# A key tile with a Gelu takes the next values and four maxima pairs, all in the maxima's own banks

## The chip, the cores and the metric

The kernel runs on all eight cores of one Trainium2 chip. Every core computes 512 of the 4096 tokens and reads the others only for keys and values, so the cores run the same program on shifted data and never wait for one another. The metric is the device time in microseconds of the slowest core. A core has a TensorE (PE, matrix products; its weight loads are listed as PEld), a VectorE (DVE), a ScalarE (ACT), a GpSimd (POOL) and a SyncE (SP), each with its own queue of instructions, worked off in order. Engines wait for one another by semaphores, which count up.

## The reference

The input x is 4096 tokens of 256 values. It is normalised, and the result is x plus an attention branch plus a two-layer branch of local attention and gated feed-forward:

```python
xn = _layernorm(x, axis=-1)
x = x + attn(xn) + ffn(xn)
# attn: 16 heads of 16 over all 4096 tokens
dots = einsum('bhid,bhjd->bhij', q, k) * DIM ** (-0.5)
out = einsum('bhij,bhjd->bhid', softmax(dots, axis=-1), v)
# ffn: two layers on the same xn, each with local attention and then
a, g = split(h @ w1 + b1, 2, axis=-1)
h = a * gelu(g, approximate=False)
x = x + h @ w2 + b2
```

The local attention has 8 heads of 64 and looks at a window of 128 tokens and the one before it.

## The kernel before, in words

After a start that builds queries, keys and values, the kernel goes through five phases of 32 slots. A slot is one key tile: 128 keys against the core's 512 queries, for a group of four heads. Slot p/t is key tile t of phase p. Phase p (1 to 4) does the attention of head group p-1: per slot four score products (`scores`, L791), four exponentials on ScalarE (`exp`, L1151) and the product with the values of the tile two behind it (`values`, L803). Beside them phases 0 to 3 find the largest score of every query for the *next* head group, so that its exponentials do not overflow: 64 maxima pairs per phase, each two matrix products of TensorE (`max_scores`, L767) into two banks of PSUM and one reduction of them by VectorE (`max_reduced`, L1429).

The third stream of work is the two-layer branch, cut into steps (t, r) for tiles t of two windows. One table deals the steps out over the slots, mostly one to a slot, and each step has four quarters that stand at fixed places in a slot's code. Five of the tiles have a feed-forward, and so a step with a Gelu: the slots 0/12, 1/6, 2/5, 3/25 and 4/27. A Gelu is two activations with a table load ahead of them and another behind them (L1230 to L1232), which stand on ScalarE's queue between a slot's second and third exponential. The next slot holds the first feed-forward products (`mlp_out`, L970) and, on VectorE, the gate products (`gated`, L1565), three ahead of the slot's first reduction and three behind it. Slots 1/6 and 3/25 also begin the next tile: a transpose (L836) and a projection (`project`, L855).

Each engine's order is written out by hand in loops over the slots. On TensorE a slot is: scores 0 and 1, a maxima pair, values, scores 2 and 3, a pair, the step's third quarter, a pair if there is a third, the last quarter. The scores have one pair of banks, and a score waits until the exponential two before it has read its bank. The maxima have the other pair. How many pairs a slot takes is set by `maxima_by_work`: two as a rule, three in some slots that have other work. Where there are three, the third goes into the banks of the scores, after waiting for all exponentials of its slot (`a_exp`), and the two pairs of banks change their parts for the slots behind (`swapped`). Every other pair waits until VectorE has reduced all pairs ahead of it (`v_mx`), its banks being theirs.

Of the kernel before, what the change touches and what calls it, by code (L numbers as in the profile page):

```python
# [39 lines left out]
NK = N // P  # L40
# [9 lines left out]
MAXP = HG * QW * NC // 2  # L50
# [53 lines left out]
def fed(t):  # L104
    return modes(t)[1] == FULL
# [119 lines left out]
    return r in (0, 1, 3, 4) or 0 <= k - 1 < len(units(t)) or (fed(t) and z in (0, 3, 4, 5, 7, 8))  # L225


def maxima_by_work(phase):

    first = 0 if phase == 1 else 1  # L230
    here = [steps_in_slot(phase * NK + jt) for jt in range(NK)]
    n = [2 if first <= jt < 28 else 0 for jt in range(NK)]
    for jt in range(first, 28):
        if any(fed(t) and r - after_units(t) in (1, 2) for t, r in here[jt]):
            n[jt] = 1
    room = [jt for jt in range(1, 28) if n[jt] == 2 and any(roomy(t, r) for t, r in here[jt])]
    more = MAXP - sum(n)
    for k in range(more):
        n[room[(2 * k + 1) * len(room) // (2 * more)]] += 1
    assert sum(n) == MAXP and max(n) == 3 and n.count(3) % 2 == 0  # L240
    return n


# [21 lines left out]
def swapped(phase, jt):  # L265

    return 1 <= phase < NHG and sum(n == 3 for n in max_of_slots(phase)[:jt]) % 2 == 1


def slot_of_max(phase, i):  # L270
# [26 lines left out]
def build(nc, a, out):  # L297
    ctx = ExitStack()
    with ctx:
# [164 lines left out]
        def max_bank(phase, i):  # L464

            if phase == 0:
                return S0 if i < EARLY or (i - EARLY) % 2 else M0
            jt, at = slot_of_max(phase, i)
            return S0 if swapped(phase, jt) != (at == 2) else M0

        def score_bank(hg, jt, h):

# [254 lines left out]
        def _(pe):  # L727
# [16 lines left out]
            def max_scores(hg, i):  # L744
                hp, w, ch = max_part(hg, i)
                bank = max_bank(hg, i)
                if hg == 0:
                    after(pe, v_mx, i if i < EARLY else i - 1)
                else:
                    jt, at = slot_of_max(hg, i)  # L750
                    if at == 2:
                        pe.wait_ge(a_exp, ((hg - 1) * NK + jt + 1) * HG)
                    else:
                        pe.wait_ge(v_mx, hg * MAXP + i)
                    if i == 0:
                        pe.wait_ge(v_mp, 4 * hg)
                        after(pe, v_o, hg - 1)
# [309 lines left out]
            for s in range(SLOTS):  # L1067
# [9 lines left out]
                if phase:  # L1077
# [1 line left out]
                    scores(hg, jt, 1)  # L1079
                    take(local_steps, [0])  # L1080
                    maxima_taken(1)
                    if jt >= 2:
                        values(hg, jt - 2)
                    take(local_steps, [1])
                    scores(hg, jt, 2)
                    scores(hg, jt, 3)
                    maxima_taken(1)
                    take(local_steps, [2])
                    maxima_taken(1)
                    take(local_steps, [3])  # L1090
                else:
# [699 lines left out]
```

## Time and profile before

| | us |
|---|---|
| median of 3 runs (lowest, highest) | 849.67 (849.15, 851.56) |
| the profiled execution, its own time | 848.26 |
| its span on the slowest core, core 5 | 846.5 |
| spans of all cores | 843.0 to 846.5 |

| engine | busy us, share of the span |
|---|---|
| PE | 736.0, 87% |
| PEld | 311.7, 37% |
| DVE | 510.7, 60% |
| ACT | 479.1, 57% |
| POOL | 155.3, 18% |

The span is from the first to the last instruction of a core; the device time is a little longer. Busy shares overlap, and a matrix product's end is modelled, so a product that follows another begins a little before the printed end of the first. The distance between two starts is what a product costs the queue. PEclk is the granted clock of TensorE as a share of 2.4 GHz; it has two levels, 1.00 (2.4 GHz) and 0.50 (1.2 GHz). In a timeline row the bracket at the end says how long the engine had been idle and which instruction released it.

### The profile page before, as it was taken

Reading aid. Unit: us, or ns where it says so; the run is one execution under the profiler, and the core shown is the slowest. Engines: PE = TensorE matmul, PEld = TensorE weight load, DVE = VectorE, ACT = ScalarE, POOL = GpSimd, SP = SyncE. Lnnn points to the kernel's source line nnn. Section 1 sums busy time; section 2 is a strip of 40 time slices with the busy share of each in tenths; the row PEclk is TensorE's granted clock in tenths of the full one; section 3 lists DMA queues with packets and bytes.
Section 4 is the critical chain, followed back from the end, with each engine's and each line's share of the span. In section 5 each row is a group of like instructions: output and inputs, shape, how many; then the busy total and the mean of one; then the engine's idle time right before and its main releaser. Section 6 shows DMA issues by size and latency. Waiting matters only on the chain.

```text
span 846.5 us, 10967 instructions; the slowest of 8 cores (843.0 to 846.5 us)
## 1 busy us (share of the span) xinstructions
PE 736.0 (87%) x3882; PEld 311.7 (37%) x3882; DVE 510.7 (60%) x846; ACT 479.1 (57%) x986; POOL 155.3 (18%) x172
## 2 busy tenths in 40 slices
PE   4897978785969898999879888899998999999987
PEld 2464545432435322333423223233333332233433
DVE  6665758878954668775464776658866553311201
ACT  1654633231535547776553565587765556898672
POOL 3012253023220024110002031242120020511000
PEclk9989989896898999999989999999999999999989
DMA  7787577302140302455413030670320202220000
GB/s 206 202 217 190 138 220 151 71 1 43 19 64 1 43 8 40 105 85 97 76 67 83 1 63 7 97 124 31 51 41 10 38 2 42 59 51 1 1 0 26
DMA packets 37085, 58.60 MB, mean 69 GB/s; under 512 B 6375, under 2 KB 25191, under 8 KB 35747
## 3 DMA queue, kind: packets, MB, share of 16 engines
q1 hardware_dynamic: 31798, 43.87, 26.3%
q0 software_dynamic: 2064, 10.88, 4.6%
q10 hardware_dynamic: 3168, 3.15, 1.5%
q8 instruction: 31, 0.51, 0.3%
q14 instruction: 24, 0.20, 0.1%
HBM read 46.03 MB, written 11.80 MB: 68 GB/s over the span
## 4 chain that ended last, share of the span: by engine, by line
PE 62%; DVE 17%; ACT 10%; issue 7%; POOL 2%; DMA 1%; SPq 0%; ACTq 0%; DVEq 0%; POOLq 0%
PE ps L803 13%; PE ps L791 11%; DVE maxima L1429 9%; PE ps L767 7%; PE ps L957 7%; PE ps L855 6%; ACT arena L1151 5%; PE ps L970 4%; PE ps L925 2%; PE ps L892 2%; PE ps L916 2%; DMA k_stage<-in_x 1%; PE ps L904 1%; PE ps L1032 1%; PE ps L888 1%
## 5 line engine op out<-in xcount | busy, mean ns | idle before, releaser
L1429 DVE TENSOR_REDUCE maxima<-ps 128x2 f32<-128x1024 f32 x256 | 311.2, 1222 | 142.2 <-PE ps L767 141.4
L1151 ACT ACTIVATE arena<-ps 128x512 f32<-128x512 f32 x512 | 276.3, 599 | 161.4 <-PE ps L791 159.9
L791 PE MATMUL ps<-q_stage,k_stage 99*128 99x512 bf16 x512 | 163.0, 392 | 19.1 <-ACT arena L1151 12.2
L803 PE MATMUL ps<-arena,v_stage 128*32 128x512 f32 x1024 | 139.7, 619 | 0.0
L767 PE MATMUL ps<-k_max,q_max 64*128 64x512 bf16 x512 | 102.7, 400 | 38.5 <-DVE maxima L1429 31.5
L791 PEld LDWEIGHTS ps<-q_stage,k_stage 99*128 99x128 bf16 x512 | 35.5, 97 | 173.5 <-ACT arena L1151 97.9
L855 PE MATMUL ps<-wqkv,xT 128*128 128x512 f32 x148 | 72.9, 617 | 7.9 <-ACT kT L1127 4.6
L767 PEld LDWEIGHTS ps<-k_max,q_max 64*128 64x128 bf16 x512 | 24.7, 94 | 130.5 <-DVE maxima L1429 86.9
L671 POOL TENSOR_TENSOR arena<-arena,tab 128x256 f32<-128x256 f32 x48 | 34.3, 743 | 207.3 <-issue 178.7
L705 POOL TENSOR_TENSOR e_sb<-e_sb,rsum 128x512 f32<-128x512 f32 x38 | 39.4, 1038 | 162.5 <-DVE rsum L1521 162.5
L957 PE MATMUL ps<-e_sb,w 128*128 128x256 f32 (+3 forms) x240 | 59.1, 388 | 2.7 <-ACT e_sb L1207 2.7
L957 PEld LDWEIGHTS ps<-e_sb,w 128*128 128x128 f32 (+1 forms) x240 | 41.0, 187 | 18.4 <-issue 6.6
L1025 PE MATMUL ps<-arena 128*128 128x512 f32 x72 | 37.5, 649 | 6.0 <-DVE arena L1417 3.0
L1184 ACT ACTIVATE e_sb<-ps,nmax 128x256 f32<-128x256 f32 x76 | 35.5, 478 | 10.0 <-DVE nmax L1515 9.6
L855 PEld LDWEIGHTS ps<-wqkv,xT 128*128 128x128 f32 x148 | 26.9, 193 | 34.1 <-issue 33.2
L1127 ACT ACTIVATE arena<-ps 128x1024 f32<-128x1024 f32 (+1 forms) x29 | 25.3, 880 | 21.0 <-PE ps L740 11.7
L657 POOL TENSOR_TENSOR arena<-arena,rn 128x512 f32<-128x512 f32 x13 | 14.0, 1075 | 120.0 <-DVE rn L1377 104.1
L1032 PE MATMUL ps<-arena 128*128 128x256 f32 x128 | 34.4, 417 | 0.2 <-ACT v_in L1127 0.2
L1515 DVE TENSOR_REDUCE nmax<-ps 128x2 f32<-128x512 f32 x38 | 25.9, 683 | 13.4 <-PE ps L892 13.4
L803 PEld LDWEIGHTS ps<-arena,v_stage 128*32 128x32 f32 x1024 | 20.3, 108 | 37.0 <-issue 23.1
L970 PE MATMUL ps<-w,arena 128*128 128x256 f32 (+3 forms) x120 | 33.2, 408 | 0.0
L1032 PEld LDWEIGHTS ps<-arena 128*128 128x128 f32 x128 | 26.9, 213 | 13.2 <-issue 6.8
(149 smaller groups left out, 742.1 us busy)
## 6 DMA issues: line engine op xcount, KB each, us to landing
k_stage<-k_parts SPq DMA_DIRECT2D x96, 128.0 KB, 5.2
k_parts<-k_stage SPq DMA_DIRECT2D x16, 384.0 KB, 5.7
k_max<-k_parts SPq DMA_DIRECT2D x48, 128.0 KB, 6.0
v_in<-v_tiles SPq DMA_DIRECT2D x16, 256.0 KB, 6.1
k_stage<-in_x ACTq DMA_DIRECT2D x6, 512.0 KB, 7.1
wqkv<-in_wqkv POOLq DMA_DIRECT2D x2, 1536.0 KB, 12.5
w<-in_w POOLq DMA_DIRECT2D x2, 1364.0 KB, 10.2
v_tiles<-v_in SPq DMA_DIRECT2D x4, 512.0 KB, 7.4
```

The lines of the kernel that those rows point to most:

```text
L705: g.tensor_tensor(e_sb[:, u % 2], e_sb[:, u % 2], rsum[:, u % 2].unsqueeze(2).to_broadcast([P, 2, ST]), ALU.mult).then_inc(g_en, 1)
L767: ins = mm(ps[:, bank + rg, :], q_max[r, hg % 2, hp, w * P:w * P + P], k_max[r, hp, ch * CQ:ch * CQ + CQ], start=True, stop=True)
L791: mm(ps[:, score_bank(hg, jt, h), :], k_stage[0:KALL, k % RING, h, at:at + P], q_stage[0:KALL, hg % 2, h, :], start=True, stop=True).then_ ...
L803: ins = mm(ps[VE * h:VE * h + VE, ACC, :], v_stage[:, k % 2, jt % KQT, VE * h:VE * h + VE], probs[:, e % PROBS, :], start=(jt == 0), stop= ...
L855: ins = mm(ps[:, F0 + b, :], (xT0, xT1)[kk][:, i * P:i * P + P], wqkv[:, kk, b * INNER:(b + 1) * INNER], start=(kk == 0), stop=(kk == 1))
L957: ins = mm(ps[0:k, F0 + (2 * p + j) % 3, (m % 2) * ST + lo:(m % 2) * ST + ST], w1[:, kk, at:at + k], hT[:, kk, lo:], start=(kk == 0), stop ...
L970: ins = mm(ps[lo:P, F2, w * D:w * D + D], uT[0:k, m, w * P + lo:w * P + P], w2[0:k, m, :], start=(m == 0), stop=(m == MT - 1))
L1025: ins = mm(ps[:, split_bank(s), :], wT[:, kk, at:at + P], xnT[:, c % 2, kk, :], start=(kk == 0), stop=(kk == 1))
L1032: ins = mm(ps[:, V_BANK, (w % 2) * D:(w % 2) * D + D], xnT[:, c % 2, kk, w * P:w * P + P], wT[:, kk, 2 * D:3 * D], start=(kk == 0), stop=( ...
L1151: nc.scalar.activation(probs[:, e % PROBS, :], ps[:, score_bank(hg, jt, h), :], ACT.Exp).then_inc(a_exp, 1)
L1184: ins = nc.scalar.activation(e_sb[:, u % 2, j, :], ps[:, F0 + j, 0:ST], ACT.Exp, bias=nmax[:, u % 2, j:j + 1], accum_out=esum[:, u % 2, j: ...
L1429: v.tensor_reduce(maxima[:].rearrange("p (r x) c -> p r x c", r=2)[:, :, hp * QW + w, ch:ch + 1], ps[:, bank:bank + 2, :], AX.X, ALU.max). ...
```

## The change

It changes four things in slots with a Gelu in phases 1 to 3, and one of them in phase 4. `gelu_here` names these slots.

1. The slot takes four maxima pairs where slots 1/6 and 3/25 took two and slot 2/5 took three.
2. The third pair of such a slot no longer goes into the banks of the scores, and the banks do not change their parts behind it. The fourth goes the same way: all four use the maxima's own pair of banks, each waiting for the reduction of the one before (`in_score_banks`).
3. The values of the next key tile in line (`values(hg, jt - 1)`) move from the next slot into this one, behind the step's third quarter. This holds in phase 4 too, where there are no maxima.
4. The other slots of the phase give up two pairs (phases 1 and 3) or one (phase 2), and the formula that picks the slots with three is spread anew over the smaller number. Slots with three pairs, before and after (a 4 marks the Gelu's slot):

| phase | three pairs before | three pairs after | four |
|---|---|---|---|
| 1 | 2 4 7 8 11 18 20 23 24 27 | 2 4 8 11 19 22 24 27 | 6 |
| 2 | 1 2 5 6 8 9 10 22 24 26 | 1 4 6 8 10 18 22 26 | 5 |
| 3 | 4 5 8 9 11 12 16 20 22 23 26 27 | 4 6 8 9 12 13 20 22 23 27 | 25 |

Each phase still has 64 pairs. Phase 0 and the start are as they were, and the orders of ScalarE, GpSimd and SyncE do not change at all.

```diff
--- before.py
+++ after.py
@@ -225,6 +225,11 @@
     return r in (0, 1, 3, 4) or 0 <= k - 1 < len(units(t)) or (fed(t) and z in (0, 3, 4, 5, 7, 8))
 
 
+def gelu_here(s):
+
+    return any(fed(t) and r == after_units(t) + 6 for t, r in steps_in_slot(s))
+
+
 def maxima_by_work(phase):
 
     first = 0 if phase == 1 else 1
@@ -233,11 +238,13 @@
     for jt in range(first, 28):
         if any(fed(t) and r - after_units(t) in (1, 2) for t, r in here[jt]):
             n[jt] = 1
+        if gelu_here(phase * NK + jt):
+            n[jt] = 4
     room = [jt for jt in range(1, 28) if n[jt] == 2 and any(roomy(t, r) for t, r in here[jt])]
     more = MAXP - sum(n)
     for k in range(more):
         n[room[(2 * k + 1) * len(room) // (2 * more)]] += 1
-    assert sum(n) == MAXP and max(n) == 3 and n.count(3) % 2 == 0
+    assert sum(n) == MAXP and max(n) == 4 and n.count(3) % 2 == 0
     return n
 
 
@@ -265,6 +272,11 @@
 def swapped(phase, jt):
 
     return 1 <= phase < NHG and sum(n == 3 for n in max_of_slots(phase)[:jt]) % 2 == 1
+
+
+def in_score_banks(phase, jt, at):
+
+    return at == 2 and max_of_slots(phase)[jt] == 3
 
 
 def slot_of_max(phase, i):
@@ -466,7 +478,7 @@
             if phase == 0:
                 return S0 if i < EARLY or (i - EARLY) % 2 else M0
             jt, at = slot_of_max(phase, i)
-            return S0 if swapped(phase, jt) != (at == 2) else M0
+            return S0 if swapped(phase, jt) != in_score_banks(phase, jt, at) else M0
 
         def score_bank(hg, jt, h):
 
@@ -748,7 +760,7 @@
                     after(pe, v_mx, i if i < EARLY else i - 1)
                 else:
                     jt, at = slot_of_max(hg, i)
-                    if at == 2:
+                    if in_score_banks(hg, jt, at):
                         pe.wait_ge(a_exp, ((hg - 1) * NK + jt + 1) * HG)
                     else:
                         pe.wait_ge(v_mx, hg * MAXP + i)
@@ -1079,13 +1091,15 @@
                     scores(hg, jt, 1)
                     take(local_steps, [0])
                     maxima_taken(1)
-                    if jt >= 2:
+                    if jt >= 2 and not gelu_here(s - 1):
                         values(hg, jt - 2)
                     take(local_steps, [1])
                     scores(hg, jt, 2)
                     scores(hg, jt, 3)
                     maxima_taken(1)
                     take(local_steps, [2])
+                    if gelu_here(s):
+                        values(hg, jt - 1)
                     maxima_taken(1)
                     take(local_steps, [3])
                 else:
```

In the orders below the changed kernel's lines stand 12 higher on TensorE (L779 for L767, L803 for L791, L815 for L803, L867 for L855, L982 for L970) and 14 higher on VectorE (L1443 for L1429, L1579 for L1565).

TensorE, phase 1, from the projection in the Gelu's slot 1/6 to the last feed-forward product of slot 1/7, before: L791 is scores, L767 maxima, L803 values, L970 `mlp_out`.

```order
L855 MATMUL ps<-wqkv,xT 128x512 x2
L791 MATMUL ps<-q_stage,k_stage 128x512 x2
L767 MATMUL ps<-k_max,q_max 128x512 x2
L803 MATMUL ps<-arena,v_stage 32x512 x4
L791 MATMUL ps<-q_stage,k_stage 128x512 x2
L767 MATMUL ps<-k_max,q_max 128x512 x2
L970 MATMUL ps<-w,arena 128x256 x3
L855 MATMUL ps<-wqkv,xT 128x512 x2
L767 MATMUL ps<-k_max,q_max 128x512 x2
L970 MATMUL ps<-w,arena 128x256 x3
```

The same stretch of the changed kernel:

```order
L867 MATMUL ps<-wqkv,xT 128x512 x2
L815 MATMUL ps<-arena,v_stage 32x512 x4
L779 MATMUL ps<-k_max,q_max 128x512 x4
L803 MATMUL ps<-q_stage,k_stage 128x512 x2
L779 MATMUL ps<-k_max,q_max 128x512 x2
L803 MATMUL ps<-q_stage,k_stage 128x512 x2
L779 MATMUL ps<-k_max,q_max 128x512 x2
L982 MATMUL ps<-w,arena 128x256 x3
L867 MATMUL ps<-wqkv,xT 128x512 x2
L982 MATMUL ps<-w,arena 128x256 x3
```

The values have moved ahead of the next slot's scores with two maxima pairs (x4) behind them, slot 1/7 has lost its values and its third pair, and in it the two maxima pairs now stand with only scores between them.

VectorE, phase 1, from slot 1/5 to slot 1/7, before: L1573 is a residual sum, L1479 to L1483 are the copies of the next tile's tokens.

```order
L1573 TENSOR_TENSOR hn<-x,b 128x512
L1429 TENSOR_REDUCE maxima<-ps 128x2 x3
L1479 COPY xT<-xT 128x1
L1482 COPY xT<-ps 128x256
L1483 COPY xT<-ps 128x256
L1429 TENSOR_REDUCE maxima<-ps 128x2
L1565 TENSOR_TENSOR arena<-arena 128x256 x3
L1429 TENSOR_REDUCE maxima<-ps 128x2
L1565 TENSOR_TENSOR arena<-arena 128x256 x2
L1565 TENSOR_TENSOR arena<-arena 42x256
```

And after:

```order
L1587 TENSOR_TENSOR hn<-x,b 128x512
L1443 TENSOR_REDUCE maxima<-ps 128x2 x3
L1493 COPY xT<-xT 128x1
L1496 COPY xT<-ps 128x256
L1497 COPY xT<-ps 128x256
L1443 TENSOR_REDUCE maxima<-ps 128x2 x3
L1579 TENSOR_TENSOR arena<-arena 128x256 x3
L1443 TENSOR_REDUCE maxima<-ps 128x2
L1579 TENSOR_TENSOR arena<-arena 128x256 x2
L1579 TENSOR_TENSOR arena<-arena 42x256
```

Two more reductions stand between the copies of the tokens and the first three gate products; one of the slot's later ones is gone behind these rows.

TensorE with its waits, phase 2, from the values of slot 2/5, the Gelu's, to the scores of slot 2/6, before:

```order
L803 MATMUL ps<-arena,v_stage 32x512 [waits a_exp]
L803 MATMUL ps<-arena,v_stage 32x512 x3
L791 MATMUL ps<-q_stage,k_stage 128x512 [waits a_exp] x2
L767 MATMUL ps<-k_max,q_max 128x512 [waits v_mx]
L767 MATMUL ps<-k_max,q_max 128x512
L767 MATMUL ps<-k_max,q_max 128x512 [waits a_exp]
L767 MATMUL ps<-k_max,q_max 128x512
L791 MATMUL ps<-q_stage,k_stage 128x512 [waits a_exp,v_mx]
L791 MATMUL ps<-q_stage,k_stage 128x512 [waits a_exp]
```

And after, from the scores of slot 2/5 on:

```order
L803 MATMUL ps<-q_stage,k_stage 128x512 [waits a_exp] x2
L779 MATMUL ps<-k_max,q_max 128x512 [waits v_mx]
L779 MATMUL ps<-k_max,q_max 128x512
L815 MATMUL ps<-arena,v_stage 32x512 [waits a_exp]
L815 MATMUL ps<-arena,v_stage 32x512 x3
L779 MATMUL ps<-k_max,q_max 128x512 [waits v_mx]
L779 MATMUL ps<-k_max,q_max 128x512
L779 MATMUL ps<-k_max,q_max 128x512 [waits v_mx]
L779 MATMUL ps<-k_max,q_max 128x512
L803 MATMUL ps<-q_stage,k_stage 128x512 [waits a_exp] x2
```

The pair that waited for the exponentials (`a_exp`) is gone; values and two pairs that wait for reductions (`v_mx`) stand in its place, and the next scores wait for the exponentials alone.

## Rows read from the trace of the kernel before

**Rows 1.** Page, part 1: busy time, share of the span, instructions of each engine

```profile
PE 736.0 (87%) x3882; PEld 311.7 (37%) x3882; DVE 510.7 (60%) x846; ACT 479.1 (57%) x986; POOL 155.3 (18%) x172
```

**Rows 2.** Timeline, TensorE, phase 1: start us, duration us, instruction, [idle <-releaser]

```profile
277.59 0.39 PE L767 MATMUL ps<-k_max,q_max 64*128 64x512 bf16 x2 [0.79 <-DVE maxima L1429]
...
283.85 1.95 PE L855 MATMUL ps<-wqkv,xT 128*128 128x512 f32 x4 [0.36 <-issue]
286.44 0.88 PE L791 MATMUL ps<-q_stage,k_stage 99*128 99x512 bf16 x2 [0.64 <-ACT arena L1151]
287.25 0.39 PE L767 MATMUL ps<-k_max,q_max 64*128 64x512 bf16 x2
287.57 1.06 PE L803 MATMUL ps<-arena,v_stage 128*32 128x512 f32 x8
288.57 0.61 PE L791 MATMUL ps<-q_stage,k_stage 99*128 99x512 bf16 x2
289.11 0.39 PE L767 MATMUL ps<-k_max,q_max 64*128 64x512 bf16 x2
289.43 1.56 PE L970 MATMUL ps<-w,arena 128*128 128x256 f32 x6
290.83 1.88 PE L855 MATMUL ps<-wqkv,xT 128*128 128x512 f32 x4
292.64 0.39 PE L767 MATMUL ps<-k_max,q_max 64*128 64x512 bf16 x2
292.96 1.76 PE L970 MATMUL ps<-w,arena 128*128 128x256 f32 x6
294.65 0.60 PE L791 MATMUL ps<-q_stage,k_stage 99*128 99x512 bf16 x2
```

**Rows 3.** Timeline, VectorE, the same stretch of phase 1

```profile
276.31 1.23 DVE L1429 TENSOR_REDUCE maxima<-ps 128x2 f32<-128x1024 f32 x1 [1.15 <-PE ps L767]
...
283.67 1.22 DVE L1429 TENSOR_REDUCE maxima<-ps 128x2 f32<-128x1024 f32 x1
284.80 1.08 DVE L1565 TENSOR_TENSOR arena<-arena 128x256 f32<-128x256 f32 x3
287.69 1.23 DVE L1429 TENSOR_REDUCE maxima<-ps 128x2 f32<-128x1024 f32 x1 [1.80 <-PE ps L767]
288.83 1.08 DVE L1565 TENSOR_TENSOR arena<-arena 128x256 f32<-128x256 f32 x3
```

**Rows 4.** Timeline, ScalarE, the exponentials behind the Gelu of phase 1

```profile
285.81 2.15 ACT L1151 ACTIVATE arena<-ps 128x512 f32<-128x512 f32 x4
```

**Rows 5.** Timeline, VectorE and TensorE, phase 2 around its Gelu

```profile
436.02 1.22 DVE L1429 TENSOR_REDUCE maxima<-ps 128x2 f32<-128x1024 f32 x1
...
439.32 0.44 PE L767 MATMUL ps<-k_max,q_max 64*128 64x512 bf16 x2 [3.44 <-ACT arena L1151]
...
439.69 1.04 PE L791 MATMUL ps<-q_stage,k_stage 99*128 99x512 bf16 x2
...
450.87 0.61 PE L791 MATMUL ps<-q_stage,k_stage 99*128 99x512 bf16 x2
```

**Rows 6.** Windows: us, then busy us (instructions) of PE, PEld, DVE, ACT, POOL; PEclk; DMA

```profile
193.70:197.10 3.40, 0.39 (x2) 0.10 (x2) 3.13 (x12) 0.04 (x1) 1.01 (x2) 1.00 0.00 0
197.20:203.00 5.80, 3.23 (x12) 1.29 (x13) 4.56 (x5) 0.00 (x0) 5.54 (x6) 0.50 0.00 0
439.60:446.30 6.70, 6.34 (x21) 1.80 (x20) 5.55 (x9) 2.17 (x4) 0.00 (x0) 0.50 0.01 2
695.60:698.90 3.30, 2.37 (x14) 0.60 (x14) 1.84 (x3) 2.13 (x4) 3.30 (x4) 1.00 0.00 0
699.00:702.30 3.30, 3.04 (x11) 0.30 (x8) 2.42 (x3) 1.78 (x4) 0.02 (x1) 0.50 0.00 0
```

**Rows 7.** Timeline, TensorE, the first scores behind the Gelu of phase 3

```profile
683.04 0.88 PE L791 MATMUL ps<-q_stage,k_stage 99*128 99x512 bf16 x2 [0.64 <-ACT arena L1151]
```

**Rows 8.** Timeline, TensorE, the first scores behind the Gelu of phase 4

```profile
819.30 2.07 PE L791 MATMUL ps<-q_stage,k_stage 99*128 99x512 bf16 x4 [3.27 <-ACT arena L1151]
```

## The prediction

> **What bounds the kernel now.** I read the page first, then the timeline of TensorE slot by slot, then VectorE's in the same stretches, then windows for the granted clock. On the page the reader sees that TensorE is busy for 87% of the span and VectorE for 60% [rows 1]: phases 1 to 4 are TensorE working through its own order, and a slot is lengthened where TensorE stops. So I look at what TensorE waits for on both sides of each Gelu.
>
> In phase 1 the Gelu holds ScalarE until 285.81, when the exponentials go on [rows 4]. TensorE works through its projection, which ends at 285.80, and then stands for 0.64 us until the scores of slot 1/7 may start [rows 2]. That is all that this Gelu costs it; from 286.44 to 294.65 nothing in the rows carries a wait. Phase 3 has the same 0.64 [rows 7]. In phase 2 it is otherwise. Slot 2/5 has no projection to put over the Gelu, and its third pair waits for the exponentials: TensorE stands for 3.44 us, until 439.32 [rows 5]. The granted clock then reads 0.50 from 439.6 to 446.3, with TensorE busy for 6.34 of these 6.7 us [rows 6]. Slot 2/6 lasts from 439.69 to 450.87, 11.18 us; slot 1/7, with products of the same kinds and number at the full clock, lasts 8.21.
>
> **What a maxima pair costs.** On TensorE's queue a pair takes 0.32 us (292.64 to 292.96) [rows 2]. The loop around its banks is longer. The reduction begins 0.44 us after the pair (287.25 to 287.69), lasts 1.23, and TensorE resumes 0.05 after its end (276.31 + 1.23 = 277.54, next pair at 277.59) [rows 2, 3]. So two pairs in the same banks stand at least 0.44 + 1.23 + 0.05 = 1.72 us apart. In a plain slot other work lies between them: values cost 1.00 (287.57 to 288.57) and scores 0.54 (288.57 to 289.11). The change puts two pairs side by side, and takes the values out from between the next two.
>
> **Slots 1/6 and 1/7, step by step.** Nothing is moved until TensorE's projection ends at 285.80. Then:
> - Values 37 start at 285.80 and cost 1.00; third pair at 286.80, its reduction from 287.24 to 288.47.
> - Fourth pair: after the third's reduction, at 288.52, a wait of 1.4 us. Its reduction lasts from 288.96 to 290.19.
> - Scores of 1/7: at 288.84, over at 289.38. Their exponentials are no hindrance, since ScalarE is free of the Gelu since 285.81.
> - First pair of 1/7: after the fourth's reduction, at 290.24, a wait of 0.9. Scores 2 and 3 follow, to 291.10. The values that used to stand here are gone.
> - On VectorE three gate products (1.08 [rows 3]) stand ahead of this pair's reduction. Before, they ran at 284.80, while TensorE stood at the Gelu. Now the two added reductions are ahead of them, so they run from 290.19 to 291.27, and the reduction from 291.27 to 292.50.
> - Second pair of 1/7: at 292.55, a wait of 1.4 to 1.5.
> - From there the queue costs 0.32 + 1.40 (first `mlp_out`, 289.43 to 290.83) + 1.81 (projection, to 292.64) + 1.69 (second `mlp_out`, 292.96 to 294.65) = 5.22 us, without the third pair that 1/7 gave up. Slot 1/8 starts at 297.77.
>
> Before, it started at 294.65. So these two slots take 3.1 us more, of which 0.3 is one more pair; the old wait of 0.64 is paid back with three waits of some 3.7 us together. Slots 3/25 and 3/26 have the same orders, and I put 3.1 us there too. Queued behind each waiting pair are the scores, and behind these ScalarE; ScalarE has time, so nothing more is added by it.
>
> **Slots 2/5 and 2/6.** Here the old wait goes. The second reduction ends at 436.02 + 1.22 = 437.24 [rows 5], with the values already done. Third pair at 437.29, reduced by 438.96; fourth at 439.01, reduced by 440.68; first pair of 2/6 at 440.73, with the gate products ahead of its reduction, which ends at 442.99; second pair at 443.04. Then 5.22 us as above and the 0.32 of the third pair, which 2/6 keeps: slot 2/7 starts at 448.58, against 450.87, a gain of 2.3 us at the full clock.
>
> **The clock.** The trace of before has no stretch with just these waits; its nearest rows give both ends. From 193.7 to 197.1, where TensorE does only maxima and waits for reductions, it is busy for 0.39 of 3.4 us, and the clock reads 0.50 from 197.2 on [rows 6]. Even from 695.6 to 698.9, busy for 2.37 of 3.3 us, the clock falls behind it, to 0.50 from 699.0 to 702.3. Between the third pair at 286.80 and the second pair of 1/7 at 292.55 the five pieces of work listed above add up to 0.32 + 0.32 + 0.54 + 0.32 + 0.54 = 2.0 us in 5.75, in between those two cases. I therefore expect the clock to fall at all three Gelus. A fall costs half of what TensorE is busy at the low level: 3.04/2 = 1.5 in the shorter of the two stretches and 6.34/2 = 3.2 in the longer. It costs nothing if the clock stays. I take the middle of the two measured, 2.3 us for each Gelu, and keep 0 and 3.2 as ends. In phase 2 the loss is already in the time before, and the 2.3 gained there is used up by it again: 0.
>
> The Trainium skill has two rules here, on the page "TensorE: Matmul & The Clock Gate". Its section "HAM oscillation — how this bites in real kernels" warns of a single long idle gap; the three new waits are each shorter than the 3.44 us of phase 2, so by it the clock stays up, and the time is that of the first rival below. Its section "A second HAM failure mode: psum-queue depth-cycling" says that short stops of TensorE between groups, while it goes round its PSUM banks, can bring the clock down as well. The stretch at 695.6 agrees with the second, and by that the forecast stands.
>
> **The other parts.** Outside the Gelu's two slots each phase has one third pair less, 3 x 0.32 = 1.0 us on TensorE's queue; with their waits for exponentials they could give back 2, and 0 where a wait is there anyway. In phase 4 the values move only from behind two scores to ahead of them, with the stop of 3.27 us [rows 8] behind both: 0, from the same work done before the same stop. Phase 0 is not touched. No transfer is moved, and ScalarE's and GpSimd's orders stay, so these cost nothing.
>
> **The sum.** 2 x (3.1 + 2.3) + 0 - 1.0 = 9.8 us. The profiled execution took 848.26, so its like would take 858.1. It lies 1.4 below the median of the runs, 849.67, from which I get 859.5.
>
> **Rivals.**
> - *The clock stays up.* The waits come as worked out, and phase 2 keeps its 2.3: 6.2 - 2.3 - 1.0 = +2.9, 852.6. For it speaks that no new wait is as long as the 3.44 us; against it the stretch at 695.6.
> - *Faster: the added work fills the Gelu and no more.* This holds if VectorE drains the pairs without stopping TensorE. For it speaks that VectorE stands idle for 1.80 us in this very stretch [rows 3]. Then 1/7 starts at 285.80 + 1.00 + 0.64 = 287.44 and lasts 8.21 - 1.32 = 6.89, to 294.33, a gain of 0.3, and so in phase 3. In phase 2 scores start when the second exponential behind the Gelu is done, some 439.3, and 6.9 of work follow, to 446.2: a gain of 4.7. With the 1.0 that is 6.3, a time of 843.4. It decides at the waits: where they cost more than 2.1 us per Gelu, clock included, nothing is left of it. I work them out at 3.7. Against it: VectorE's order, with the two reductions ahead of the gate products.
> - *No difference.* The clock stays up and the waits of phases 1 and 3 come to half: 3.1 - 2.3 - 1.0 = -0.2, 849.5. For this the gate products would have to run in the gap after 284.89; they stand behind the added reductions, so I hold it for unlikely.
> - *It does not do what it says.* For two of the five Gelus that is sure (phases 0 and 4), and counted above.
>
> **How the numbers follow.** Forecast 0.72, clock stays up 0.18, no difference 0.04, faster 0.06. What a measurement of this kernel can tell from no change is about 0.3%, 2.5 us; 852.6 is just outside. That gives slower 0.90, same 0.04, faster 0.06. The forecast's own range runs from 1.5 to 3.2 us for each fall of the clock, some 857 to 863. The whole range must take in the clock that stays, and runs from 852.5 to 863.
>
> **What would show it.** In the profile after: in 1/6 and 3/25 a fourth pair some 1.7 us after the third, released by a reduction; in 1/7 and 3/26 waits of 0.9 and 1.4 us at the pairs, and gate products that start after the fourth reduction; PEclk at 0.50 for some 3 to 7 us behind each of the two; in 2/5 no stop of over 3 us. The stretch from the projection of 1/6 to the scores of 1/8 (283.85 to 294.65) should grow from 10.8 us to some 16. The forecast is wrong if the second pair of 1/7 follows without a wait, or if the clock reads 1.00 through both stretches.

## The result, and the profile after

The changed kernel takes 856.25 us (median; the lowest run 854.47) against 849.77 for the one before (849.15 to 851.56), a ratio of 1.0066 with a 95% interval from 1.0052 to 1.0079. Two of its six runs, at 908 and 940 us, had one half of the chip at a much lower clock than the other; medians take in such runs, ratios leave them out. It is slower by about 5.6 us (4.4 to 6.7), where 9.8 was forecast. The sign is as predicted. The time lies in the whole range, 852.5 to 863, but just under the forecast's own part of it, some 857 to 863: it is the room left for a clock that stays up that takes it in. One term of the sum, the third pairs given up, lies outside its bounds. The kernels of the experiments below were run beside runs of the kernel before, and their ratios are against those.

The page shows little of it. First its row for the maxima products before, then after (busy us, mean ns of one, idle us ahead of them and what ended most of it):

```profile
L767 PE MATMUL ps<-k_max,q_max 64*128 64x512 bf16 x512 | 102.7, 400 | 38.5 <-DVE maxima L1429 31.5
```

```profile
PE 738.8 (87%) x3882; PEld 315.2 (37%) x3882; DVE 512.1 (60%) x846; ACT 479.2 (56%) x986; POOL 155.0 (18%) x172
L779 PE MATMUL ps<-k_max,q_max 64*128 64x512 bf16 x512 | 102.7, 400 | 44.5 <-DVE maxima L1443 40.0
```

As many products, as long, and TensorE idles 6 us more ahead of them, 8.5 us more of it released by VectorE's reductions. Its busy time grew by 2.8 us against [rows 1] with the same instructions: more of them ran at the lower clock.

To see where that happened, the kernel is divided at the first scores product of a slot. The table gives the time from that of one slot to that of a later one, the median of the eight cores of the profiled execution:

| stretch (slots) | before | after | difference |
|---|---|---|---|
| 1/6 and 1/7, a Gelu and the slot behind it | 14.66 | 19.03 | +4.37 |
| 1/8 to 1/17 | 47.52 | 48.26 | +0.74 |
| 1/18 to 1/31 | 62.67 | 61.57 | -1.10 |
| 2/0 to 2/4 | 27.14 | 26.18 | -0.96 |
| 2/5 and 2/6, a Gelu and the slot behind it | 18.87 | 18.08 | -0.79 |
| 2/7 to 2/31 | 111.95 | 110.57 | -1.38 |
| 3/0 to 3/24 | 113.80 | 113.60 | -0.20 |
| 3/25 and 3/26, a Gelu and the slot behind it | 14.66 | 20.00 | +5.34 |
| these stretches together | | | +6.0 |
| 1/0 to 1/5 | 34.56 | 34.61 | +0.05 |
| 3/27 to the end | 154.00 | 152.75 | -1.25 |
| 1/0 to the end, median of the whole | 600.37 | 605.06 | +4.7 |

In 3/27 to the end the change moves one group of values, and the two slots that it touches, 4/27 and 4/28, take 7.81 us together before and after. The 1.25 us lie in slots whose order is the same and whose time differs from core to core: the whole stretch takes 152.2 to 155.2 us before and 152.0 to 155.2 after, so they are not put down to the change. What is left is the start, 245.4 us before and 245.7 after, which the change does not touch. On single cores of the profiles taken for this document it lasts from 242.6 to 258.7 us. A whole time carries that, so the experiments are compared by stretches as well.

The timeline of TensorE after, phase 1, core 7 (the slowest), answers [rows 2]:

```profile
285.65 1.96 PE L867 MATMUL ps<-wqkv,xT 128*128 128x512 f32 x4 [0.36 <-issue]
287.53 1.07 PE L815 MATMUL ps<-arena,v_stage 128*32 128x512 f32 x8
288.53 0.39 PE L779 MATMUL ps<-k_max,q_max 64*128 64x512 bf16 x2
290.25 0.39 PE L779 MATMUL ps<-k_max,q_max 64*128 64x512 bf16 x2 [1.32 <-DVE maxima L1443]
290.57 0.60 PE L803 MATMUL ps<-q_stage,k_stage 99*128 99x512 bf16 x2
291.96 0.39 PE L779 MATMUL ps<-k_max,q_max 64*128 64x512 bf16 x2 [0.79 <-DVE maxima L1443]
292.28 0.61 PE L803 MATMUL ps<-q_stage,k_stage 99*128 99x512 bf16 x2
294.10 0.39 PE L779 MATMUL ps<-k_max,q_max 64*128 64x512 bf16 x2 [1.21 <-DVE maxima L1443]
294.42 2.93 PE L982 MATMUL ps<-w,arena 128*128 128x256 f32 x6
297.14 2.23 PE L867 MATMUL ps<-wqkv,xT 128*128 128x512 f32 x4
299.21 1.65 PE L982 MATMUL ps<-w,arena 128*128 128x256 f32 x6
300.80 0.60 PE L803 MATMUL ps<-q_stage,k_stage 99*128 99x512 bf16 x2
```

The stop of 0.64 us for the exponentials is gone. In its place stand three stops, each ended by a reduction: at the fourth pair (1.32), at the first pair of slot 1/7 (0.79) and at its second (1.21). From the third pair on, 288.53 to 290.25 and 290.25 to 291.96, the pairs stand 1.72 and 1.71 us apart, which is the loop of pair and reduction that the prediction put together from [rows 2, 3]. Behind the last stop the six feed-forward products take 2.93 us, against 1.56 before.

VectorE in the same stretch (answers [rows 3]):

```profile
288.96 1.23 DVE L1443 TENSOR_REDUCE maxima<-ps 128x2 f32<-128x1024 f32 x1 [2.28 <-PE ps L779]
290.68 1.23 DVE L1443 TENSOR_REDUCE maxima<-ps 128x2 f32<-128x1024 f32 x1 [0.49 <-PE ps L779]
291.82 1.09 DVE L1579 TENSOR_TENSOR arena<-arena 128x256 f32<-128x256 f32 x3
292.82 1.22 DVE L1443 TENSOR_REDUCE maxima<-ps 128x2 f32<-128x1024 f32 x1
```

The gate products have moved behind both added reductions, and the pair of 291.96 waits for them before it is reduced, from 292.82 on. VectorE's 2.28 us of idle time lie ahead of all this, while TensorE is at the projection and the values.

The windows after answer [rows 6]: phase 1 between the stops and behind them, and behind the Gelus of phases 2 and 3 (columns as there):

```profile
289.00:294.20 5.20, 1.96 (x10) 0.51 (x10) 4.71 (x7) 2.17 (x4) 0.00 (x0) 1.00 0.04 11
294.50:297.70 3.20, 3.20 (x7) 2.44 (x8) 1.67 (x3) 0.00 (x0) 0.00 (x0) 0.50 1.07 147
...
444.70:451.30 6.60, 6.04 (x14) 3.10 (x13) 4.09 (x8) 1.09 (x2) 0.00 (x0) 0.50 0.00 0
693.80:697.10 3.30, 3.30 (x8) 2.22 (x9) 1.91 (x4) 0.00 (x0) 0.00 (x0) 0.50 0.00 0
```

While it stops and goes, TensorE is busy for 1.96 of 5.2 us at the full clock, 2.4 GHz. Then the clock reads 0.50, 1.2 GHz, just where the dense work begins. It does so behind all three Gelus, as before it did behind the one of phase 2.

Phase 2 after, TensorE around its Gelu (answers [rows 5]):

```profile
439.64 1.07 PE L815 MATMUL ps<-arena,v_stage 128*32 128x512 f32 x8
441.14 0.39 PE L779 MATMUL ps<-k_max,q_max 64*128 64x512 bf16 x2 [0.44 <-DVE maxima L1443]
442.86 0.39 PE L779 MATMUL ps<-k_max,q_max 64*128 64x512 bf16 x2 [1.33 <-DVE maxima L1443]
...
444.58 0.61 PE L779 MATMUL ps<-k_max,q_max 64*128 64x512 bf16 x2 [0.79 <-DVE maxima L1443]
...
446.71 0.61 PE L779 MATMUL ps<-k_max,q_max 64*128 64x512 bf16 x2 [0.56 <-DVE maxima L1443]
```

The long stop of 3.44 us is broken up into four, which add up to 3.1. The clock is down again by the pair of 444.58 (0.61 us, where one at the full clock has 0.39).

### The profile page after: what moved, and what is told of

It reads as the page before. It is cut to its first block, busy times and chain, and to the rows that moved or that the text cites. A ratio compares the mean times of both kernels' runs of the same rounds, so it can differ in the third digit from the quotient of the medians.

```text
span 853.9 us, 10963 instructions; the slowest of 8 cores (849.1 to 853.9 us)
## 1 busy us (share of the span) xinstructions
PE 738.8 (87%) x3882; PEld 315.2 (37%) x3882; DVE 512.1 (60%) x846; ACT 479.2 (56%) x986; POOL 155.0 (18%) x172
## 4 chain that ended last, share of the span: by engine, by line
PE 61%; DVE 18%; issue 8%; ACT 8%; POOL 3%; DMA 2%; SPq 0%; ACTq 0%; DVEq 0%; POOLq 0%
PE ps L815 12%; PE ps L803 10%; DVE maxima L1443 9%; PE ps L779 7%; PE ps L969 7%; PE ps L867 6%; PE ps L982 4%; ACT arena L1165 3%; PE ps L937 2%; PE ps L904 2%; PE ps L928 2%; DMA k_stage<-in_x 2%; PE ps L916 1%; PE ps L1044 1%; PE ps L900 1%
## 5 line engine op out<-in xcount | busy, mean ns | idle before, releaser
L1443 DVE TENSOR_REDUCE maxima<-ps 128x2 f32<-128x1024 f32 x256 | 311.2, 1223 | 146.4 <-PE ps L779 145.6
L803 PE MATMUL ps<-q_stage,k_stage 99*128 99x512 bf16 x512 | 161.8, 390 | 17.7 <-ACT arena L1165 11.0
L779 PE MATMUL ps<-k_max,q_max 64*128 64x512 bf16 x512 | 102.7, 400 | 44.5 <-DVE maxima L1443 40.0
L815 PE MATMUL ps<-arena,v_stage 128*32 128x512 f32 x1024 | 138.0, 612 | 0.0
L803 PEld LDWEIGHTS ps<-q_stage,k_stage 99*128 99x128 bf16 x512 | 35.4, 97 | 166.6 <-ACT arena L1165 94.0
L867 PE MATMUL ps<-wqkv,xT 128*128 128x512 f32 x148 | 76.0, 639 | 7.8 <-ACT kT L1141 4.6
L779 PEld LDWEIGHTS ps<-k_max,q_max 64*128 64x128 bf16 x512 | 24.7, 94 | 137.3 <-DVE maxima L1443 96.2
L867 PEld LDWEIGHTS ps<-wqkv,xT 128*128 128x128 f32 x148 | 28.5, 204 | 36.0 <-issue 34.7
L982 PE MATMUL ps<-w,arena 128*128 128x256 f32 (+3 forms) x120 | 36.5, 441 | 0.0
L815 PEld LDWEIGHTS ps<-arena,v_stage 128*32 128x32 f32 x1024 | 20.2, 108 | 37.8 <-issue 24.2
```

The costliest lines, as they stand in the source:

```text
L779: ins = mm(ps[:, bank + rg, :], q_max[r, hg % 2, hp, w * P:w * P + P], k_max[r, hp, ch * CQ:ch * CQ + CQ], start=True, stop=True)
L803: mm(ps[:, score_bank(hg, jt, h), :], k_stage[0:KALL, k % RING, h, at:at + P], q_stage[0:KALL, hg % 2, h, :], start=True, stop=True).then_ ...
L815: ins = mm(ps[VE * h:VE * h + VE, ACC, :], v_stage[:, k % 2, jt % KQT, VE * h:VE * h + VE], probs[:, e % PROBS, :], start=(jt == 0), stop= ...
L867: ins = mm(ps[:, F0 + b, :], (xT0, xT1)[kk][:, i * P:i * P + P], wqkv[:, kk, b * INNER:(b + 1) * INNER], start=(kk == 0), stop=(kk == 1))
L982: ins = mm(ps[lo:P, F2, w * D:w * D + D], uT[0:k, m, w * P + lo:w * P + P], w2[0:k, m, :], start=(m == 0), stop=(m == MT - 1))
L1443: v.tensor_reduce(maxima[:].rearrange("p (r x) c -> p r x c", r=2)[:, :, hp * QW + w, ch:ch + 1], ps[:, bank:bank + 2, :], AX.X, ALU.max). ...
```

## The experiments

**The two halves of the change, each alone.** First theory: the stops come from the added pairs, and the moved values make them longer, because the values no longer stand between pairs of the next slot. Rival: the stops come from the values' new place alone. `values_stay` keeps four pairs and puts the values back:

```diff
-                    if jt >= 2 and not gelu_here(s - 1):
+                    if jt >= 2:
                         values(hg, jt - 2)
...
-                    if gelu_here(s):
-                        values(hg, jt - 1)
```

> The changed kernel with one part undone: the values stay in the slot behind the Gelu, at their old place between the two maxima pairs; the four pairs in their own banks remain. Theory (the pairs wait for one another's reductions, and values that have left the next slot no longer cover such a wait): slots 1/6 and 1/7 together lose 1.0 us against the changed kernel's 19.0, since 1.0 us of values goes back into the last wait; the same in 3/25 and 3/26; slots 2/5 and 2/6 keep their time within 0.5. Where the clock still falls, 854; where it now stays up, 851. Rival (the moved values alone cost the time, the pairs ride along): back to the time before, 850, less the 1.5 to 3 us that the other slots gained, so 847 to 848.

`pairs_stay` keeps the moved values and takes the pairs as before:

```diff
-        if gelu_here(phase * NK + jt):
-            n[jt] = 4
```

> The changed kernel with the other part undone: the plan of maxima pairs is that of the kernel before (two pairs in slots 1/6 and 3/25, three in 2/5 with the third in the scores' banks), and only the values move into the Gelu's slot. Theory: nothing is added that waits twice for a reduction, so slots 1/6 and 1/7 come to 14.7 us within 0.3, as before; in 2/5 the values fill 1.0 us of the 3.44 us stop, so 2/5 and 2/6 come to 17.8 or less instead of 18.9; the other slots as before. In all 848.7, or 847 if the clock stays up behind 2/5. Rival (the moved values cost the time): slower than before by 4 us or more, 854.

Measured: ratios 1.0007 (0.9982 to 1.0033) and 1.0015 (0.9981 to 1.0050), neither to be told from no change. By stretches they are. With the moved values alone, slots 1/6 and 1/7 take 14.54 us and 3/25 and 3/26 too, 0.12 less than before: there is no new stop. With the pairs alone they take 17.59 and 16.34 us. So the pairs make the stops, and the values' new place makes them longer. By how much, a core shows on which the clock stayed up. TensorE of `values_stay`, core 2, slot 3/26:

```profile
686.27 0.39 PE L779 MATMUL ps<-k_max,q_max 64*128 64x512 bf16 x2 [0.79 <-DVE maxima L1441]
686.59 1.06 PE L815 MATMUL ps<-arena,v_stage 128*32 128x512 f32 x8
687.59 0.60 PE L803 MATMUL ps<-q_stage,k_stage 99*128 99x512 bf16 x2
688.41 0.39 PE L779 MATMUL ps<-k_max,q_max 64*128 64x512 bf16 x2 [0.21 <-DVE maxima L1441]
688.73 1.56 PE L982 MATMUL ps<-w,arena 128*128 128x256 f32 x6
```

With the values back between the two pairs the second waits 0.21 us instead of 1.21: just the 1.00 that they cost on the queue, in a distance of the pairs that stays at 2.14 us. Here the feed-forward products behind last 1.56 us, at the full clock. In phase 1 of the same kernel they do not on any core (17.57 to 17.61 us), and in phase 3 not on two cores (17.55 and 17.61 against 16.34 on the six others).

In phase 2 the moved values alone cut the old stop, as TensorE of `pairs_stay` shows on core 2, where the same row had 3.44 [rows 5]:

```profile
437.86 0.61 PE L777 MATMUL ps<-k_max,q_max 64*128 64x512 bf16 x2 [2.44 <-ACT arena L1163]
```

Yet 2/5 and 2/6 still take 18.31 us (18.87 before; 17.8 or less was expected). The pair's 0.61 us show that on this core the clock was already down; on cores 0, 3, 4 and 6 it is down by the next pair, which lasts 0.61 there.

**The clock held up.** Theory: the falls are worth some 2 us in each of the three places, and come only from TensorE's having too little to do between its stops. Rival: the slots got longer by their stops alone, and the clock costs little. `clock_held` is the changed kernel with 13 products more at each of these Gelus, into a free bank; nothing reads them. They stand where TensorE would wait: 5 between the slot's third and fourth pair, 3 and 5 ahead of the two pairs of the next slot (`behind`):

```diff
+            def idle_products(n):
+
+                for _ in range(n):
+                    mm(ps[:, F2, :], identb[:], masks[:].rearrange("p b n -> p (b n)"), start=True, stop=True)
...
+                    if behind:
+                        idle_products(3)
                     maxima_taken(1)
...
+                    if behind:
+                        idle_products(5)
                     maxima_taken(1)
...
+                    if gelu_here(s) and phase < NHG:
+                        idle_products(5)
```

> The changed kernel with matrix products added that nothing reads: five ahead of the fourth pair of a Gelu's slot in phases 1 to 3, three ahead of the first and five ahead of the second pair of the next slot, each of 512 columns into a bank that is free there, about 0.2 us each, so that TensorE works where it would wait. It tells the price of the clock apart from that of the waits. Theory: the granted clock reads 1.00 through all three stretches, and their lengths are those of the waits alone: 1/6 and 1/7 17.8 us (19.0 in the changed kernel), 2/5 and 2/6 16.6 (17.8 to 18.5), 3/25 and 3/26 17.8 (19.0 to 20.3); with a second fall that some cores had behind 1/8 gone as well, 851.5 to 852.5 in all. Rival (the clock's level does not matter here, the waits set the time): 856, as the changed kernel.

Measured: ratio 1.0021 (0.9993 to 1.0048), and 17.34 us in phase 1, 16.18 in phase 2 and 17.34 in phase 3, on all eight cores within 0.04. TensorE and the window, phase 2, core 5:

```profile
444.72 0.39 PE L779 MATMUL ps<-k_max,q_max 64*128 64x512 bf16 x2 [0.44 <-DVE maxima L1455]
445.04 1.25 PE L786 MATMUL ps<-masks,identb 128*128 128x512 bf16 x5
446.43 0.39 PE L779 MATMUL ps<-k_max,q_max 64*128 64x512 bf16 x2
446.76 0.60 PE L808 MATMUL ps<-q_stage,k_stage 99*128 99x512 bf16 x2
447.20 0.81 PE L786 MATMUL ps<-masks,identb 128*128 128x512 bf16 x3
448.15 0.39 PE L779 MATMUL ps<-k_max,q_max 64*128 64x512 bf16 x2
...
450.60 1.56 PE L987 MATMUL ps<-w,arena 128*128 128x256 f32 x6
```

```profile
444.70:450.70 6.00, 5.58 (x26) 1.90 (x26) 5.06 (x8) 4.05 (x8) 0.00 (x0) 1.00 0.09 34
```

The pairs keep their distance of 1.71 and 1.72 us, the idle products fill what was a stop, and the clock reads 1.00 through it; in phases 1 and 3 the feed-forward products behind last 1.56 us on every core, at the full clock. This separates the two costs. The stops cost 17.34 - 14.66 = 2.7 us in phases 1 and 3 at the full clock. The falls cost 19.03 - 17.34 = 1.7, 18.08 - 16.18 = 1.9 and 20.00 - 17.34 = 2.7 us in phases 1, 2 and 3. Elsewhere the clock of `clock_held` still falls on some cores: 2/7 to 2/31 take some 112 us on five of them and 110.56 on three, which is part of why its whole time cannot be told from that of the kernel before, where 851.5 to 852.5 was expected.

**The gate products first.** On VectorE the three gate products stand ahead of the third pair's reduction again:

```diff
-                if quarter in (0, 1) and fed(t) and z == 7:
+                early = t in (2, 3, 5)
+                if quarter == 2 and fed(t) and z == 6 and early:
+                    for m in range(MT // 2):
+                        gated(t, m)
+                if quarter in (0, 1) and fed(t) and z == 7 and not (early and quarter == 0):
```

> The changed kernel with VectorE's order altered behind the three Gelus of phases 1 to 3: the first three gate products stand ahead of the third pair's reduction, in the time in which VectorE is idle, instead of behind the fourth's. Theory: the wait ahead of the second pair of the next slot falls from some 1.5 to 0.9 us, 0.6 us in each of the three places, 854.5 in all; the two other waits stay. Rival (the gate products have time anyway, the waits are of the pairs alone): 856, no change.

Measured: ratio 1.0040 (1.0017 to 1.0062); 1/6 and 1/7 take 18.61 us, 0.42 less than after, 3/25 and 3/26 19.61 (0.40 less), and 2/5 and 2/6 18.03 (0.05 less), where 0.6 was expected in each place. From 1/0 to the end nothing is left of it (606.0 us against 605.1 after): 1/8 to 1/17 take some 49.2 us on all eight cores. The order on VectorE is a small part of the loss; the loop of pair and reduction is the large one.

**The change in phase 2 alone.** `gelu_here` is limited to the slots of phase 2, where TensorE stood for 3.44 us anyway:

```diff
-    return any(fed(t) and r == after_units(t) + 6 for t, r in steps_in_slot(s))
+    return s // NK == 2 and any(fed(t) and r == after_units(t) + 6 for t, r in steps_in_slot(s))
```

> The change in one place alone: the four pairs, the moved values and the new spread of third pairs in phase 2; phases 1, 3 and 4 are those of the kernel before. Theory (the loss is all in 1/6 to 1/7 and 3/25 to 3/26, where a projection already covered the Gelu): 1/6 and 1/7 14.7 us and 3/25 and 3/26 14.7 us again, phase 2 keeps what the changed kernel has, 26.2 for 2/0 to 2/4 (27.1 before), 17.8 to 18.5 for 2/5 and 2/6 (18.9), 110.6 for 2/7 to 2/31 (111.9): 3.0 us faster than before, ratio 0.9965. Rival (four pairs in one pair of banks cost time wherever they stand): slower than before, 1.001 or more.

Measured: ratio 0.9980 (0.9939 to 1.0020). 1/6 to 1/7 and 3/25 to 3/26 are back at 14.66, 2/0 to 2/4 keep 26.18. 2/5 and 2/6 take 18.47, and 2/7 to 2/31 take 110.6 on three cores and 112.0 on the others. By stretches the loss behind the two other Gelus is gone. Of the 3.0 us that were expected, 1.3 show from 1/0 to the end (600.37 and 599.11), less than this measurement can tell, and the ratio alone does not exclude the rival's 1.001.

**The third pairs.** What other slots give up was forecast at 1.0 us and came to 3.6. The trace shows how. TensorE of before, core 5, from the third pair of slot 2/2 on:

```profile
420.99 0.39 PE L767 MATMUL ps<-k_max,q_max 64*128 64x512 bf16 x2
421.31 0.60 PE L791 MATMUL ps<-q_stage,k_stage 99*128 99x512 bf16 x2
422.71 0.39 PE L767 MATMUL ps<-k_max,q_max 64*128 64x512 bf16 x2 [0.79 <-DVE maxima L1429]
```

And after, core 7, where 2/2 has no third pair:

```profile
424.10 1.99 PE L969 MATMUL ps<-e_sb,w 128*128 128x256 f32 x8
425.93 0.60 PE L803 MATMUL ps<-q_stage,k_stage 99*128 99x512 bf16 x2
426.46 0.39 PE L779 MATMUL ps<-k_max,q_max 64*128 64x512 bf16 x2
```

The third pair took 0.42 from its own slot (6.69 to 6.27 us) and then made the next slot's first pair wait for its reduction, 0.86 with what hangs on it (3.79 to 2.93). So it cost 1.28 us where the next slot is short, and the same at 2/9 with 2/10 (1.28), 2/24 with 2/25 (1.25) and 3/16 with 3/17 (1.28). Where the next slot has much work of its own the wait is covered: 1/23 and 3/11 gave 0.22 each, and 1/20 with 1/21 gave 0.48. Where one was added, it cost 0.22 at 1/22 and 0.48 at 3/6 with 3/7, but 1.14 at 2/18, where it stood for 0.67 us until the exponentials of its own slot were done, and 1.13 at 3/13 with 3/14.

To test that a third's price is set by its place, `thirds_placed` is the kernel before with some thirds in other slots: in phase 1 from 18 and 20 to 19 and 22, in phase 2 from 2, 9 and 24 to 4, 20 and 21, in phase 3 from 16 to 6. Rival: a third costs its 0.32 wherever it stands.

```diff
+THIRDS = {1: (2, 4, 7, 8, 11, 19, 22, 23, 24, 27), 2: (1, 4, 5, 6, 8, 10, 20, 21, 22, 26), 3: (4, 5, 6, 8, 9, 11, 12, 20, 22, 23, 26, 27)}
```

> The kernel before with its Gelus untouched and as many third pairs as before, but some of them in other slots: 18 and 20 to 19 and 22 in phase 1, 2, 9 and 24 to 4, 20 and 21 in phase 2, 16 to 6 in phase 3. Theory (a third pair ahead of a short slot costs twice, 0.4 us in its own slot and 0.9 in the next, whose first pair waits for its reduction; ahead of a slot with other work it costs 0.2 to 0.4): 1/18 to 1/31 61.8 us (62.7 before), 2/0 to 2/4 26.2 (27.1), 2/7 to 2/31 110.3 (111.9), 3/0 to 3/24 113.0 (113.8): 4 us faster, ratio 0.995. Rival (a third pair costs its 0.32 us on TensorE wherever it stands, and their number decides): no difference, 1.000.

Measured: ratio 0.9998 (0.9964 to 1.0032); the start stretch of cores 0 and 1 was 257 and 255 us in its profile. By the times alone this is the rival's 1.000, where 0.995 was expected; by stretches it is not: 1/0 to the end take 597.0 us against 600.4. In detail: 1/18 to 1/31 61.79 (62.67 before), 2/0 to 2/4 26.18 (27.14), 3/0 to 3/24 112.98 on four cores (113.77 on the shortest before), and 2/5 and 2/6 18.04 (18.87). But 2/7 to 2/31 stayed at 111.91: 2/9 and 2/10 gave 1.28 and 2/24 and 2/25 1.25, and the thirds at 2/20 and 2/21 lengthened slots 2/20 to 2/22 by 1.03, 0.42 and 1.04. There the expectation missed. It is not the first pair of a next slot that stands here; core 2 shows two other stops:

```profile
508.87 0.39 PE L778 MATMUL ps<-k_max,q_max 64*128 64x512 bf16 x2 [0.64 <-ACT arena L1162]
517.13 0.63 PE L847 MATMUL ps<-mats,x_state 128*128 128x128 f32 x4 [1.32 <-DVE x L1542]
```

The first is the third pair of 2/20, which waits for the exponentials of its own slot. The second is the transpose in 2/22, which waits for a residual sum of VectorE; before, it waited 0.29 us. On VectorE that sum now begins at 516.46, behind the reduction of 2/21's third pair (515.32 to 516.55). So a third's price is set by its place, but the first pair of the next slot is only one of the places where it is paid.

**Both put together.** `both` takes the change in phase 2 only, and a table of thirds picked by the prices above for the pairs that are left:

```diff
+THIRDS = {1: (2, 3, 7, 8, 19, 20, 22, 23, 24, 25), 2: (1, 4, 6, 8, 10, 20, 21, 22), 3: (4, 5, 6, 8, 9, 11, 12, 20, 22, 23, 26, 27)}
```

> The change in phase 2 alone, together with third pairs placed by hand: 2 3 7 8 19 20 22 23 24 25 in phase 1, 1 4 6 8 10 20 21 22 in phase 2, 4 5 6 8 9 11 12 20 22 23 26 27 in phase 3. Theory: 1/0 to 1/5 33.7 us (34.6 before), 1/18 to 1/31 61.5, phase 2 26.2 + 18 + 109.5, 3/0 to 3/24 113.0: 6 us faster than before, ratio 0.993. Rival (thirds cost the same everywhere): no better than the kernel with phase 2 alone, 0.9965.

`both_held` adds idle products to that: 5, 3 and 5 around the Gelu of phase 2, 13 in slot 4/28 behind the last Gelu, and 10 ahead of a transpose in slot 1/1. Nothing reads them.

```diff
+                if t == 2:
+                    idle_products(10)
...
+                    if s == (NHG + 1) * NK - 4:
+                        pe.wait_ge(a_gb, FFN0[NT] * MT)
+                        idle_products(13)
```

> The kernel just before, with matrix products added that nothing reads, into a bank free at the time, so that TensorE works where it would stand: 5, 3 and 5 around the Gelu of phase 2, 13 where it waits for the Gelu of phase 4, and 10 ahead of the transpose of 1/1, which waits for VectorE. Theory (half of what TensorE does at the low clock is lost, and the clock stays up if it works on): 2/5 and 2/6 16.2 us instead of 18, 1/0 to 1/5 2 us shorter, 4/28 to the end 2 us shorter: 6 us faster than the kernel without them, 12 faster than before, ratio 0.986. Rival (the clock's falls are hidden by other waits, or added products only use up time): no faster than the kernel without them, 0.993 or more.

Measured: `both` 843.74 us against 850.69, ratio 0.9936 (0.9905 to 0.9968); `both_held` 845.10, ratio 0.9905 (0.9867 to 0.9943). Both beat the kernel before, and so the changed one; which of the two is faster the intervals do not tell (the twelve runs of `both_held` lie between 838 and 850 us). Of `both_held` 0.986 was expected, a larger gain than was measured. From slot 1/0 to the end, the median over the cores is 600.37 us before, 594.03 for `both` and 588.29 for `both_held`. The latter has 31.63 us in 1/0 to 1/5 (34.56 before), 16.18 in 2/5 and 2/6 and 23.61 from 4/29 on (25.59), and gives 1.1 back in 1/8 to 1/17 against `both` (47.64 and 46.59). On two cores of its profile the start lasted 258 to 259 us, so its time shows less than its stretches.

## Why the prediction came out as it did

- *The stops behind the Gelus: right.* Forecast 1.4, 0.9 and 1.4 to 1.5 us, measured 1.32, 0.79 and 1.21; 3.1 us per Gelu at the full clock, measured 2.7. The loop of 1.72 us came out to the hundredth. The third stop is 0.2 shorter since the gate products cost VectorE 1.00 (291.82 to 292.82) instead of 1.08 and begin 0.09 ahead of the printed end of the reduction. One reading is off without consequence: when the gate products ran at 284.80, TensorE was at its projection (283.85 to 285.80) and did not stand.
- *The clock falls at all three Gelus: right, and its price roughly.* Forecast 2.3 each, measured 1.7, 1.9 and 2.7, on all eight cores. The section "A second HAM failure mode: psum-queue depth-cycling" of the Trainium skill's page "TensorE: Matmul & The Clock Gate" tells of short stops between groups of products that bring the clock down. The trace agrees: on core 7 no stop between the third pair of 1/6 and the fall was longer than 1.32 us. Some luck was in it. The row at 695.6, which the prediction leaned on, is one core's: behind the same stops of 3/27 (0.64 and 0.30 us) core 4 of the same execution keeps its clock, and slot 3/28 takes 2.61 us on cores 0, 1, 2 and 4 and 3.69 to 3.85 on the others. Core 4 before, slot 3/28:

```profile
699.50:702.10 2.60, 2.14 (x12) 0.40 (x12) 2.57 (x4) 1.90 (x5) 0.70 (x1) 1.00 0.00 0
```

- *A second fall: not foreseen, and not shown to come from the change.* 1/8 to 1/17 take 47.5 us on four cores and 49.0 on the other four, +0.74 in the median, and the difference lies in slot 1/9. TensorE of after, core 0, around the start of 1/9, and its window:

```profile
308.06 0.39 PE L779 MATMUL ps<-k_max,q_max 64*128 64x512 bf16 x2 [0.64 <-ACT arena L1165]
308.74 0.71 PE L803 MATMUL ps<-q_stage,k_stage 99*128 99x512 bf16 x2 [0.29 <-DVE maxima L1443]
309.43 3.49 PE L867 MATMUL ps<-wqkv,xT 128*128 128x512 f32 x4
```

```profile
308.00:311.50 3.50, 3.15 (x7) 1.28 (x8) 2.41 (x3) 2.00 (x4) 1.44 (x2) 0.66 0.00 0
```

  The stops of 0.64 and 0.29 us stand in the kernel before as well, where 1/9 takes 6.57 us on all eight cores. But `only_phase2` and `thirds_placed`, whose orders are those of before up to 1/17, have the same fall in 1/9 on one core and on two (8.1 to 8.2 us), so it does not need the change. `gates_first` has it on all eight cores; `clock_held`, with the clock up at the Gelu, on none (three of its cores have one in 1/14 instead). Whether the change makes it likelier, and what decides it on a core, stays open.
- *Phase 2: 0 forecast, -0.8 measured, and the change of this Gelu is not shown to be its cause.* With the clock held up (`clock_held`) the two slots gain 18.87 - 16.18 = 2.7, where 2.3 was forecast, and the fall took 1.9 of it. But `thirds_placed`, where this Gelu keeps its order and its long stop, takes 18.04 us too (core 2):

```profile
436.97 0.61 PE L778 MATMUL ps<-k_max,q_max 64*128 64x512 bf16 x2 [3.36 <-ACT arena L1162]
```

  Both kernels moved a third pair from 2/2 to 2/4; in `thirds_placed` the gain lies partly in slot 2/5, shorter by the 0.3 that 2/4 is longer, and partly in a clock that came back earlier in 2/6.
- *Phase 4: 0 forecast, and right.* 4/27 and 4/28 take 7.81 us together before and after.
- *The third pairs given up: the step that failed.* The prediction priced them by TensorE's queue, "3 x 0.32 = 1.0 us", and kept 2 as the most that they could give. Measured: 1.10 + 0.96 + 1.38 + 0.20 = 3.6 us. The mechanism left out is that a third pair delays the next slot's first pair through VectorE, by up to 0.86 us on top of the 0.42 in its own slot; the row with its 0.79 us stood in the trace before, as did the same wait in [rows 2] at 277.59, where it was read only as an end of the loop.
- *The sum.* The forecast was 2 x (3.1 + 2.3) + 0 - 1.0 = 9.8. With the measured terms it is 4.37 + 5.34 + 0.74 - 0.79 - 3.64 = 6.0 us, next to 5.6 (4.4 to 6.7) from the times and 4.7 from 1/0 to the end. Of the difference of 3.8, 2.6 is the third pairs, 1.1 the two Gelus and 0.8 phase 2, less 0.7 for the second fall.
- *The rivals.* "The clock stays up" and "no difference" are excluded by the clock's 0.50 behind every Gelu, and "faster" by the three stops. The latter's mark, VectorE's idle time of 1.80 us, was true and of no use: it lies ahead of the pairs. In `values_stay` the clock did stay up behind the Gelu of phase 3 on six cores, with 0.21 us in place of 1.21 at the last stop; the rival was not far off.

## What to carry to other kernels

Work that is dealt into a gap is paid at the pace of its own loop (here 1.72 us for a product of 0.32, since one pair of banks is filled and drained in turn), so it fills a gap only where something else stands between two turns. The price of an item that can stand in several places is read by taking the difference of the slot it is in *and the next one*; here it ranged from 0.2 to 1.3 us for one and the same pair. And where short stops follow one another, the clock needs a term of its own: behind them it fell, and the fall cost 1.7 to 2.7 us beside 2.7 for the stops. A fall seen on one core is to be looked for on the others before it is counted on.

## What the runs showed of the hardware

Products that nobody reads made these slots shorter: 13 of them, some 3.3 us of TensorE's time, in stops that stayed as long as they were, kept the granted clock at 1.00 and took 2/5 and 2/6 from 18.1 us in the median (17.74 to 18.46) to 16.18 on every core. The clock's fall behind the same order is not the same on all cores. Slots 3/25 and 3/26 after take 19.03 us on core 7 and 20.01 on core 0; on core 7 the pair behind the last stop still runs at the full clock, on core 0 it already lasts longer:

```profile
693.31 0.39 PE L779 MATMUL ps<-k_max,q_max 64*128 64x512 bf16 x2 [1.21 <-DVE maxima L1443]
```

```profile
692.69 0.61 PE L779 MATMUL ps<-k_max,q_max 64*128 64x512 bf16 x2 [1.21 <-DVE maxima L1443]
```

So a fall's price has a spread of about 1 us from core to core that the order of the instructions does not set, and the slowest core sets the time.
